# Moving half of the Q product, the third x1 add and the sample's source passes between engines in a two-layer spectral and 5x5 convolution kernel

### What does this kernel compute?

```python
def _L0_conv_ref(x, coeff_real, coeff_imag, proj):
    Wc = einsum('or,rijc->oijc', proj, coeff_real) + 1j * einsum('or,rijc->oijc', proj, coeff_imag)
    x_ft = rfftn(x, axes=(-2, -1))
    out_modes = einsum('bcij,oijc->boij', x_ft[:, :, :32, :32], Wc)
    ...
    return irfftn(out_ft, s=(H, W), axes=(-2, -1))

def _L1_conv_ref(x, weight):          # weight (32, 32, 5, 5), x padded by 2, mode 'reflect'
    ...

x = x + _L0_conv_ref(_gn(x), L0_conv_coeff_real, L0_conv_coeff_imag, L0_conv_proj)
x = x + _L1_conv_ref(_gn(x), L1_conv_weight)
```

### What does the change do?

GpSimd subtracts only the first half of Q in full chunks, and VectorE the second (`make_half_q`, ahead of `low(u, R_)`). The x1 add of pair 9 moves on VectorE from behind `make_y2` to the end of the period, next to the following `make_m`; its border copies on ScalarE move from ahead of `high(u, Q_)` to behind `high(ch, I_)`, still ahead of the three `stage` copies. The source passes leave the sample boundary: for the sample after next, their first half goes to ScalarE and the second half and the transpose to VectorE, in late periods of a sample. The last chunk's stores of y0 and y1 get a semaphore each.

```diff
                     def make_q(u):
                         pool.wait_ge(e_ready, nth(pair(u, 1 if short(u) else 3)) + 1)
-                        make(u, Q_, two(e_ring, u, 2), two(e_ring, u, 1))
+                        nc.gpsimd.tensor_tensor(point[:, Q_, 0], one(e_ring, u, 2), one(e_ring, u, 1), ALU.subtract
+                                                ).then_inc(pt_ready[Q_], 1)
...
+                    def source_high(b, par):
+                        act.wait_ge(y_in[par], (b - par) * 8 + 16)
+                        if not isinstance(b, int) or b > 0:
+                            act.wait_ge(src_ready, b)
+                        my = y_modes[:, par].rearrange("p (k r j) -> p j k r", k=KI, r=2)
+                        for n, s, r, sign in SOURCE:
+                            last = nc.scalar.activation(y_src[:, :, n, :, s], my[:, :, :, r], ACT.Copy, scale=sign)
+                        last.then_inc(src_high, 1)
...
                     def high(ch, k, before_it):
                         act.wait_ge(pt_ready[k], count(ch, LAST if k == I_ else CHUNKS))
+                        if k == Q_ and not short(ch):
+                            act.wait_ge(q_half, count(ch, LAST))
...
                     def keep_q(u):
...
-                                act.wait_ge(last_stored, u.b * 64 + 64)
+                                act.wait_ge(last_y1, u.b * 32)
...
                         high(ch, P_, count(v))
+                        if two_more(ch) and ch.um == ROWED + 1:
+                            source_high(ch.b + 2, ch.par)
...
                         keep_q(ch)
-                        maybe_border(ch, 9, has_next)
                         if more:
                             high(u, Q_, count(ch))
                         if with_rows:
                             rows(ch.b + 1, 1 - ch.par, g, 2)
                         if not short(ch):
                             high(ch, I_, ch.b * LAST if fixed(ch) and ch.um == 0 else count(v, LAST))
+                        maybe_border(ch, 9, has_next)
                         for k in range(10, 13):
                             p = pair(ch, k, has_next)
                             if p is not None:
                                 stage(p)
...
-                    def source(b, par):
...
+                    def source_low(b, par, parts):
+                        dve.wait_ge(src_high, b + 1)
+                        for n, s, r, sign in parts:
...
+                    def source_turned(b):
+                        dve.wait_ge(src_low, b * SRC + SRC)
...
+                    def make_half_q(u):
+                        nc.vector.tensor_tensor(point[:, Q_, 1], one(e_ring, u, 5), one(e_ring, u, 4), ALU.subtract
+                                                ).then_inc(q_half, 1)
...
                         make_m(v)
                         if has_next and fixed(ch) and ch.um == ROWED + 1:
+                            dve.wait_ge(y0_done, ch.b * CHUNKS + 1)
+                            scalars_of(ch.b + 1, 1 - ch.par)
                             move_edge_rows(ch.b + 1, 1 - ch.par)
                         low(ch, P_)
...
                         if more:
                             make_p(u)
+                            if not short(u):
+                                make_half_q(u)
                             low(u, R_)
                         if not short(v):
                             make_y2(v)
-                        maybe(x1, ch, 9, has_next)
                         if not short(ch):
                             make_i(ch)
                         if more:
                             low(u, Q_)
                         if not short(ch):
                             low(ch, I_)
-
-                    def sample(b, par, has_next):
-                        if has_next:
-                            dve.wait_ge(y0_done, b * CHUNKS + 1)
-                            source(b + 1, 1 - par)
-                        periods(dve, b, par, has_next, period)
+                        maybe(x1, ch, 9, has_next)
+                        if two_more(ch) and ch.um == ROWED + 2:
+                            source_low(ch.b + 2, ch.par, SOURCE[:2])
+                        if two_more(ch) and ch.um == ROWED + 3:
+                            source_low(ch.b + 2, ch.par, SOURCE[2:])
+                        if two_more(ch) and ch.um == ROWED + 4:
+                            source_turned(ch.b + 2)
```

More of the change, by code:

```diff
@@ L792, in two_conv_layers @@
             lo_ready = [sem(f"lo_ready{k}") for k in range(PRODUCTS)]
+            q_half = sem("q_half")
             conv_done = [sem(f"conv_done{k}") for k in range(PRODUCTS)]
@@ L795, in two_conv_layers @@
             both_done, y0_done, y1_done, y2_done = sem("both_done"), sem("y0_done"), sem("y1_done"), sem("y2_done")
-            y0_stored, y1_stored, last_stored = sem("y0_stored"), sem("y1_stored"), sem("last_stored")
+            y0_stored, y1_stored = sem("y0_stored"), sem("y1_stored")
+            last_y0, last_y1 = sem("last_y0"), sem("last_y1")
             y2_stored = [sem(f"y2_stored{i}") for i in range(2)]
@@ L799, in two_conv_layers @@
             center_in = [sem(f"center_in{i}") for i in range(2)]
+            src_high, src_low = sem("src_high"), sem("src_low")
             src_ready, one_ready = sem("src_ready"), sem("one_ready")
@@ L804, in two_conv_layers @@
             pe_waits, sp_waits = sem("pe_waits"), sem("sp_waits")
-            SRC = 3
+            SOURCE = ((0, 0, 0, 1.0), (0, 1, 1, -1.0), (1, 0, 1, 1.0), (1, 1, 0, 1.0))
+            SRC = len(SOURCE)
             GROUPS = C // 2
@@ L824, in count, with two_more @@
                 return ch.b * per + ch.i * 2 + (ch.um + 1)
+            def two_more(ch):
+                return fixed(ch) and not isinstance(ch.b, int)
             def before(ch):
@@ L854, in two, with one @@
                 return ring[:, a:b + 1:3] if b > a else ring[:, a::b - a]
+            def one(ring, ch, slot):
+                return ring[:, (CHUNK * (ch.um % 2) + slot) % RING]
             def point_of(ch, k):
@@ L929, in store_y0 @@
                         sp.wait_ge(y0_done, count(v) + 1)
-                        store(y0, 0, v, last_stored if short(v) else y0_stored)
+                        store(y0, 0, v, last_y0 if short(v) else y0_stored)
                     def store_y1(v):
                         sp.wait_ge(y1_done, count(v))
-                        store(y1, 1, v, last_stored if short(v) else y1_stored)
+                        store(y1, 1, v, last_y1 if short(v) else y1_stored)
                     def store_y2(v):
@@ L958, in sample @@
                         if not isinstance(b, int) or b < B - 2:
-                            sp.wait_ge(src_ready, b * SRC + (SRC + 2))
+                            sp.wait_ge(src_low, b * SRC + SRC)
                             sp.sem_inc(sp_waits, 1)
@@ L990, in _ @@
                         sp.wait_ge(y2_stored[h], B * 64 * ((CHUNKS - h) // 2) + 64)
-                    sp.wait_ge(last_stored, B * 64 + 64)
+                    sp.wait_ge(last_y0, B * 32 + 32)
+                    sp.wait_ge(last_y1, B * 32)
                 @block.gpsimd
@@ L1157, in rows @@
                             row_banks[bank].rearrange("p (c m q) -> p c m q", c=2, m=KB)).then_inc(rows_kept, 1)
+                    def source_high(b, par):
[6 more added lines that the diff above has]
+                        last.then_inc(src_high, 1)
                     def one_group(b, g, place):
-                        act.wait_ge(src_ready, b * SRC + SRC)
+                        act.wait_ge(src_ready, b + 1)
                         nc.scalar.copy(y_one[:, place], y_t[:, :, ds(g * 2, 2)].rearrange("p m c -> p c m")
@@ L1208, in keep_y0 @@
                         act.wait_ge(y0_stored, v.b * (64 * LAST) + v.i * 128 + 64 * v.um + 64)
-                        act.wait_ge(last_stored, v.b * 64 + 64)
+                        act.wait_ge(last_y0, v.b * 32 + 32)
                         nc.scalar.activation(wide(v, y0[:]).rearrange("p s w -> p (s w)"),
@@ L1245, in period @@
                                 stage(p)
+                    source_high(0, 0)
                     for u in range(BANKS):
@@ L1269, in _ @@
                     keep_q(first)
-                    border(pair(first, 9))
                     high(after(first), Q_, 1)
                     high(first, I_, None)
+                    border(pair(first, 9))
                     for k in range(10, 13):
                         stage(pair(first, k))
+                    source_high(1, 1)
                     samples(act, lambda b, par, has_next: periods(act, b, par, has_next, period))
@@ L1279, in _, with scalars_of @@
                 def _(dve):
-                    def source(b, par):
+                    def scalars_of(b, par):
                         nc.vector.tensor_copy(cur[:, par], scalars[:, b])
-                        dve.wait_ge(y_in[par], (b - par) * 8 + 16)
```

(25 more changed lines are left out.)

### Where does the old version spend its time?

How to read it: one execution, slowest core, us unless ns; L and a number is a source line. 1 busy time by engine, 2 the same in 40 slices (tenths; PEclk the granted TensorE clock), 3 DMA queues, 4 the chain that set the end, 5 groups by cost and what they waited for, 6 DMA issues and landing times.

```text
span 4612.0 us, 155622 instructions
## 1 busy us (share of the span) xinstructions
PE 4230.4 (92%) x60178; PEld 2287.0 (50%) x60178; DVE 4356.0 (94%) x4250; ACT 2112.4 (46%) x3542; POOL 1241.7 (27%) x534
## 2 busy tenths in 40 slices
PE   7999995389999999999999999999999999999998
PEld 3444444245554555455545554555455545554555
DVE  8999897699999999999999999999999999999998
ACT  1222221245554555455545554555455545554554
POOL 0000000033333333333333333333333333333332
PEclk9999996599999999999999999999999999999999
DMA  9899894246665666566656665666566656665665
GB/s 408 366 396 379 349 396 122 70 119 154 148 156 136 154 149 154 136 154 149 156 136 154 150 154 136 154 149 155 137 153 150 153 136 152 151 154 146 151 154 123
DMA packets 372649, 830.51 MB, mean 180 GB/s; under 512 B 70145, under 2 KB 71425, under 8 KB 339329
## 3 DMA queue, kind: packets, MB, share of 16 engines
q1 hardware_dynamic: 372352, 826.53, 63.2%
HBM read 554.66 MB, written 271.58 MB: 179 GB/s over the span
## 4 chain that ended last, share of the span: by engine, by line
DVE 29%; issue 16%; SPq 14%; POOL 7%; PE 6%; DMA 5%; ACT 3%; DVEq 0%; ACTq 0%; POOLq 0%
DVE e_ring L1343 10%; SPq L908 9%; POOL point L996 7%; DVE x_ring L1328 6%; PE acc L1047 5%; SPq L925 5%; DVE split L1357 5%; DMA x_ring<-x 5%; DVE y L1374 4%; ACT split L1184 2%; DVE point L1348 2%; DVE y L1366 1%; PE area L1062 1%; DMA result<-y 0%; DVE y L1380 0%
## 5 line engine op out<-in xcount | busy, mean ns | idle before, releaser
L1047 PE MATMUL acc<-split,taps 64*64 64x512 f16 x43104 | 2591.8, 378 | 134.2 <-ACT y L1202 56.0
L1047 PEld LDWEIGHTS acc<-split,taps 64*64 64x64 f16 x43104 | 1426.8, 107 | 1211.8 <-issue 367.6
L1357 DVE SCALAR_TENSOR_TENSOR split<-point,cur,split 128x1032 f16<-128x1032 f32 (+1 forms) x872 | 1286.1, 1480 | 100.2 <-ACT split L1184 99.9
L996 POOL TENSOR_TENSOR point<-e_ring 128x1032 f32<-128x1032 f32 (+1 forms) x352 | 827.6, 2351 | 1579.4 <-DVE split L1357 1571.2
L1184 ACT ACTIVATE split<-point,cur 128x1032 f16<-128x1032 f32 (+1 forms) x872 | 986.3, 1136 | 30.4 <-PE acc L1047 14.1
L996 POOL TENSOR_TENSOR point<-x_ring 128x1032 f32<-128x1032 f32 (+1 forms) x176 | 412.8, 2345 | 1038.7 <-DVE e_ring L1343 842.3
L295 DVE BATCH_NORM_STATS2 bn<-x_pair 128x6 f32<-128x512 f32 x1024 | 620.0, 679 | 56.3 <-DMA x_pair<-x 27.9
L1328 DVE SCALAR_TENSOR_TENSOR x_ring<-area,cur,x_ring 128x1024 f32<-128x1024 f32 x520 | 648.8, 1273 | 14.8 <-DMA x_ring<-x 9.3
L1343 DVE SCALAR_TENSOR_TENSOR e_ring<-x_ring 128x2064 f32<-128x2064 f32 (+2 forms) x353 | 633.2, 1794 | 0.0
L1047 PE MATMUL acc<-split,center 64*64 64x512 f16 x8256 | 604.9, 381 | 0.0
L1062 PE MATMUL area<-cols,staged 64*128 64x512 f32 x2080 | 546.7, 628 | 62.5 <-ACT staged L1169 58.5
(11 more groups left out here) (134 smaller groups left out, 2100.4 us busy)
## 6 DMA issues: line engine op xcount, KB each, us to landing
x_ring<-x SPq DMA_DIRECT2D x2056, 128.0 KB, 2.7
x_pair<-x SPq DMA_DIRECT2D x128, 2048.0 KB, 13.3
result<-y SPq DMA_DIRECT2D x2048, 128.0 KB, 2.4
coeff_raw<-coeff_re SPq DMA_DIRECT2D x32, 128.0 KB, 2.9
coeff_raw<-coeff_im SPq DMA_DIRECT2D x32, 128.0 KB, 3.0
x_ring<-x SPq DMA_DIRECT2D x48, 64.0 KB, 2.4
modes_store<-modes_y SPq DMA_DIRECT2D x1, 2048.0 KB, 6.3
y_modes<-modes_store SPq DMA_DIRECT2D x8, 256.0 KB, 2.8
```

What stands on the lines that cost most here:

```text
L996: nc.gpsimd.tensor_tensor(point_of(ch, k), a, b, ALU.subtract).then_inc(pt_ready[k], 1)
L1047: last = nc.tensor.matmul(bank[2 * C * c:2 * C * (c + 1), s], lhs, split[rows, k, g_part, c, a:a + W], start=first and a == 0 and n == 0, ...
L1357: nc.vector.scalar_tensor_tensor(half(ch, k, 1), point_of(ch, k), cur[:, ch.par, GAIN:GAIN + 1], half(ch, k, 0), ALU.mult, ALU.subtract).t ...
```

### What were the times without the change?

| | before |
|---|---|
| time, median of 3 | 4614.26 us |
| profiled execution, time and span | 4613.89 us, 4612.0 us |
| mean granted TensorE clock | 0.972 of full |
| VectorE (DVE) busy | 4356.0 us, 94% |
| TensorE (PE) busy | 4230.4 us, 92% |
| ScalarE (ACT) busy | 2112.4 us, 46% |
| GpSimd (POOL) busy | 1241.7 us, 27% |

### What was predicted before the run?

VectorE was taken to bound the convolution stage, repeating every 20.8 us. 4614 + 111 (101 for half of Q, 10 small losses) - 25 at boundaries = 4700 us, placed at 4697 us, range 4650 to 4735.

### What happened to the run time?

Run time went up by 2.3%.

The changed kernel takes 4718.69 us, median of 4 runs (4716.97 to 4741.1), against 4614.48 us for the kernel before, run beside it. The ratio is 1.0226, 95% interval 1.0203 to 1.0248: 104 us slower. The forecast was 4697 us.

A forecast was written before the change was run, and what follows sets the result against it.

The forecast's parts named there:

- The stall beside GpSimd's Z goes, and a wait for ScalarE of the same size comes: Convolution stage: moving the x1 add ends low(P)'s stall, but P's high part comes late, so low(P) still starts 1.25 us late.
- the forecast's strongest opposite case: ScalarE has P's high part ready in time; 168 periods shorten by 0.65 us, near 4480 us; faster by over 0.2%: 0.07.
- The half of Q costs 0.60 us a period on VectorE: VectorE's added half of Q takes 0.6 us behind another pass, in 168 full periods: +101 us.
- Its halving on GpSimd brings nothing: GpSimd's Q falls from 2.4 to 1.3 us, yet low(Q) still waits some 0.2 us: nothing gained.
- the lost filler: The x1 add (1.2 us), which filled VectorE's time before Q's high part was ready, has left that place.
- 10 us for small losses: An allowance of 10 us for small losses, added to the 101 us for VectorE's half of Q.
- 3.5 us gained at each of seven boundaries: At sample boundaries the 8.2 us source stretch leaves the path; after costs, 3.5 us gained at each of seven, -25 us.
- 5.1 were forecast: The source passes taken off the sample boundary come back later as single passes, costing 5.1 us.
- the returning low(P) stall: With the sample-boundary change, low(P)'s 1.2 us stall returns, set against the boundary gain.
- the 2 us wait at the boundary: At the sample boundary about 2 us of waiting may go, besides the 8.2 us source stretch.

### Why was the prediction right in direction and size?

The main cause: in the convolution stage VectorE's list, with its waits for ScalarE, sets the period. VectorE got half a subtraction more to do in each (0.61 us), while the 1.2 us stall that the moved x1 add was to remove only changed its cause. The change takes 1.0226 times the time before (4718.69 against 4614.48 us), and a regular full period (one of the 15 alike among a sample's 22) went from 20.79 to 21.59 us.

1. *The stall beside GpSimd's Z goes, and a wait for ScalarE of the same size comes: right.* Before, the low pass of P on VectorE took 2.57 us next to the Z subtraction. After, it took 1.29 us but started after 1.21 us of idle time (forecast: 1.25 us), because ScalarE first waits for the moved x1 add and then makes its border copies and three stagings before the high part of P. With that high part put ahead of them, and nothing else changed, this wait vanished, a full period fell from 21.59 to 20.33 us, and the kernel took 0.9819 of the time before (0.9795 to 0.9842). That shows the mechanism by an intervention. It also shows that the forecast's strongest opposite case, P's high part ready in time and 0.65 us less a period, needed only that one order: with it a period took 0.46 us less than in the kernel before.

2. *The half of Q costs 0.60 us a period on VectorE: right.* Added to the boundary parts alone (the source passes moved to late periods, and the separate semaphores of the last stores), with the x1 add in its old place, it took a full period from 20.79 to 21.39 us.

3. *Its halving on GpSimd brings nothing: right against the kernel before, but only as a sum of two things.* The prediction named the lost filler, not its full price. With the x1 add moved and all of Q left to GpSimd, a full period took 21.95 us (ratio 1.0356): the pass that makes I, which reads two SBUF tiles, took 2.44 us and ended 1.09 us after Q, where it takes 1.34 us beside half of Q. So next to the moved add, the half of Q on VectorE gains 0.36 us a period; next to the add in its old place it loses 0.60 us. Neither part's price can be told without the other: a full period is 20.79 us with neither, 21.39 with the half of Q alone, 21.95 with the moved add alone and 21.59 with both.

4. *10 us for small losses: too small, the term that was mis-sized.* 0.66 us a period were forecast, 0.60 and an estimated 0.06; 0.81 us were measured (means over the regular periods of seven samples). Of these, 0.61 us are the half of Q. Another 0.12 us come from the stretch between the starts of low(R) and low(Q). Before, two chains led to Q's high part and ended at nearly the same time: GpSimd's Q, and the x1 add with its border copies. The stretch took 5.09 us, still 5.09 with Q alone halved, and 4.97 with the add alone moved. With both it takes 4.02 us, so 1.07 us were won; but the x1 add, which took 1.20 us inside this stretch, now takes them behind it. The last 0.07 us are the swap of point 1: from the start of m to that of the addition behind low(P) it was 3.62 us and is 3.69 us, so the wait is a little longer than the stall was. Over the 120 regular full periods the missing 0.15 us make 18 of the 22 us by which the time exceeded the forecast.

5. *3.5 us gained at each of seven boundaries, 25 us in all: too much, and another miss hid it.* With only the source passes moved and the last stores' semaphores split, the kernel took 0.28% less (0.07 to 0.49%), 13 us in all. The stretch with the source passes did shrink (30.84 to 22.17 us in one sample). But the passes that came back in late periods took 2.48, 2.53 and 2.30 us, 7.3 us where 5.1 were forecast; no run shows the 5.1. Their periods grew from 20.40 to 23.56, from 20.66 to 22.27 and from 18.34 to 19.66 us, and the first period of a sample from 19.68 to 22.81 us. With the boundary parts alone these four grew nearly as much, by 8.1 of the 9.2 us, so the placed passes and the returning low(P) stall, which the forecast named, account for most. All told, what lies outside the 120 regular periods was forecast at 7 us (25 less, and 0.66 us more in each of 48 other full periods) and came to 5 us. That agreement is luck: the boundary parts alone brought 14 us there and not 25, and the rest of the change cost 20 us there and not 32.

What the prediction did not see is that the 2 us wait at the boundary comes back. The pass low(Q) waited 2.08 us there before, and 2.50 us in the changed kernel. With the boundary parts alone it waited at none of the seven boundaries, though at two of them m waited 2.4 us. At the boundary there is no y2 pass, and the x1 add has left too, so VectorE's I pass started at 3325.76, ahead of GpSimd's half of Q at 3325.92, which then took 2.21 us instead of 1.28; low(Q) came late, the x1 add and the stagings behind it too, and TensorE stood still for 4.43 us. The granted clock read 0.50 of full in 3333 to 3337, which is the 1.2 GHz level, and eight add matmuls took 3.78 us that otherwise take 1.99. In this sample a later wait of low(Z) for ScalarE, 1.13 us, followed. A pause of TensorE there is not new: the kernel before stood still for 6.59 us at the boundary, and the clock read 0.57 in 3252 to 3260. Its row:

```profile
3256.37 1.50 PE L1047 MATMUL acc<-split,taps 64*64 64x512 f16 x12 [6.59 <-ACT y L1202]
```

Then VectorE's, GpSimd's and TensorE's timelines of the changed kernel at its boundary, and two stretches in which the columns are the stretch and its length, the busy us of PE, PEld, DVE, ACT and POOL, the granted clock, the DMA share and GB/s:

```profile
3325.76 1.22 DVE L1383 TENSOR_TENSOR point<-e_ring 128x1032 f32<-128x1032 f32 x1
3329.49 2.50 DVE L1388 SCALAR_TENSOR_TENSOR split<-point,cur,split 128x1032 f16<-128x1032 f32 x2 [2.50 <-ACT split L1208]
...
3325.92 2.21 POOL L1020 TENSOR_TENSOR point<-e_ring 128x516 f32<-128x516 f32 x1 [5.33 <-DVE split L1388]
...
3334.07 3.78 PE L1075 MATMUL area<-cols,staged 64*128 64x512 f32 x8 [4.43 <-ACT staged L1191]
...
3333.00:3337.00 4.00, 2.93 (x8) 1.26 (x8) 2.78 (x4) 3.74 (x8) 1.59 (x1) 0.50 0.00 0
3337.00:3342.00 5.00, 5.00 (x66) 2.06 (x68) 5.00 (x4) 0.00 (x0) 1.60 (x1) 0.73 0.38 81
```

The rule behind points 1, 3 and 5, as the traces have it: a VectorE pass with two SBUF inputs and a GpSimd subtraction do not run together, and whichever starts second ends about one pass after the first (1.09 us for I, 1.15 us for half of Q); a VectorE pass with one input in PSUM runs beside GpSimd at its own pace (1.27 us for y2). The Trainium skill, page "SBUF — State Buffer", section "Who interferes with whom", states it as an exclusive lock: "Issue order, not op shape, decides who blocks." By that rule I is held when all of Q is under way, and half of Q is held when I has begun; the two rows, 2.44 us for I and 2.21 us for half of Q, agree with it.

Still open is what the late Q at the boundary costs. The first period of a sample took between 20.30 and 23.06 us in the changed kernel, and with the same pause of 4.4 us ahead of it 21.59 us in one sample and 22.81 in another; no kernel with another order there was run.

### What carries over to other kernels?

When a pass is moved to cover one stall, ask two things of its old place and its new one: what had run under it (here GpSimd's Q, 1.1 us of which lay bare once the add was gone) and which engine's in-order list hangs on its end (here ScalarE's, on which the high part of P stood behind 1.2 us of border copies and stagings, and the first of these waits for the add). If a wait takes a stall's place at the same size, look at the order of the releasing engine's list before shrinking any work: one item put ahead made a ratio of 1.0226 into 0.9819. Idle time of a third engine that grows with the period (TensorE's 243 us) may be slack: here it fell to 79 us when the period fell, with the stagings in the same place behind the add.

### What did the runs show of the hardware?

- Contention between VectorE and GpSimd works in both directions and by whole instructions: passes of 1.2 to 1.3 us became 2.44 to 2.57 us on VectorE, and a 1.28 us half of Q became 2.21 us on GpSimd where VectorE had begun 0.16 us sooner.
- At one boundary of the changed kernel TensorE paused for 4.43 us; the granted clock read 0.99 in 3325 to 3333 and 0.50 in 3333 to 3337, and the adds in it took 1.9 times as long (3.78 against 1.99 us). The kernel before had a pause of 6.59 us at its boundary and a clock of 0.57 there. With the boundary parts alone five of the seven boundaries had no such pause, and the clock read 1.00 in them.
